# Regrouping 384 q and k channels from four tiles of 96 to three tiles of 128 in the first stage of a vision block

**Trace summary.** The page is one execution under the profiler, slowest core; times in us unless marked ns, Lnnn a source line. Parts: engine busy times, 40 slices in busy tenths (PEclk is TensorE's granted clock), DMA queues, the critical chain, the costliest instruction groups (busy, mean ns, idle before and its releaser), DMA issues. The chain is left out here.

```text
span 3560.1 us, 33915 instructions; the slowest of 8 cores (3526.5 to 3560.1 us)
## 1 busy us (share of the span) xinstructions
PE 2740.4 (77%) x8292; PEld 1255.0 (35%) x8328; DVE 3065.3 (86%) x3633; ACT 2416.9 (68%) x3378; POOL 1962.5 (55%) x1367
## 2 busy tenths in 40 slices
PE   6999999738999996888762288777667767676768
PEld 2444444414545543332220022243212344444322
DVE  5999999968888882899993499999788999999968
ACT  4888878615555554788772387788667888888743
POOL 4666666514444444677661377689415655555654
PEclk9888888759888898898875699999879999999989
DMA  3122121023334432464323800000300000000038
GB/s 92 54 58 63 58 56 55 23 71 91 98 89 96 99 92 64 131 166 133 104 87 57 163 23 13 12 14 14 108 21 10 7 8 7 8 7 7 32 90 217
DMA packets 173514, 231.25 MB, mean 65 GB/s; under 512 B 37765, under 2 KB 84357, under 8 KB 171114
## 3 DMA queue, kind: packets, MB, share of 16 engines
q1 hardware_dynamic: 173322, 229.08, 25.3%
HBM read 125.24 MB, written 103.78 MB: 64 GB/s over the span
## 5 line engine op out<-in xcount | busy, mean ns | idle before, releaser
L2149 POOL TENSOR_TENSOR d_hc<-d_h,d_hc 128x512 f32<-128x512 f32 (+2 forms) x384 | 625.8, 1630 | 413.1 <-DVE d_h L2201 373.9
L2201 DVE TENSOR_TENSOR_SCAN d_h<-d_da,d_h,d_b_ps 128x512 f32<-128x512 f32 x680 | 840.7, 1267 | 12.8 <-issue 5.5
L2271 ACT ACTIVATE d_da<-d_dt,d_zero,d_a 128x512 f32<-128x512 f32 x704 | 515.8, 807 | 0.4
L2187 DVE TENSOR_TENSOR d_b_ps<-d_b_ps,d_du 128x1024 f32<-128x1024 f32 x352 | 425.8, 1210 | 63.6 <-PE d_b_ps L2349 52.9
L2389 PE MATMUL d_y_ps<-d_hc,d_ident 128*128 128x256 f32 (+1 forms) x1280 | 470.8, 492 | 10.3 <-POOL d_hc L2149 8.1
L348 DVE SCALAR_TENSOR_TENSOR a_acc_ps<-a_raw,a_wdw,a_acc_ps 96x512 f32<-96x512 f32 x693 | 461.5, 744 | 0.0
L641 PE MATMUL a_qkv_ps<-a_x,a_wqkv 96*96 96x512 f32 x768 | 422.0, 695 | 0.0
L2335 PE MATMUL d_raw_ps<-d_dts,d_w_dt 128*64 128x512 f32 (+1 forms) x480 | 205.0, 658 | 240.2 <-ACT d_dt L2262 134.2
L306 POOL TENSOR_TENSOR a_qc<-a_qc,a_prod 96x512 f32<-96x512 f32 x231 | 293.3, 1270 | 144.1 <-ACT a_prod L526 126.5
L2349 PE MATMUL d_b_ps<-d_bcs,d_sel 128*64 128x512 bf16 (+1 forms) x930 | 225.1, 400 | 141.2 <-DVE d_h L2201 138.3
L2130 POOL TENSOR_TENSOR d_du<-d_dt,d_u 128x512 f32<-128x512 f32 x176 | 248.4, 1411 | 141.0 <-ACT d_dt L2262 90.2
(11 more groups left out here) (228 smaller groups left out, 5341.8 us busy)
## 6 DMA issues: line engine op xcount, KB each, us to landing
b_raw<-v SPq DMA_DIRECT2D x64, 288.0 KB, 6.1
a_x_in<-in_x SPq DMA_DIRECT2D x32, 384.0 KB, 3.9
x<-a_x SPq DMA_DIRECT2D x32, 384.0 KB, 3.0
v<-a_v_raw SPq DMA_DIRECT2D x32, 384.0 KB, 4.4
b_x<-x SPq DMA_DIRECT2D x32, 384.0 KB, 5.2
x<-b_x SPq DMA_DIRECT2D x32, 384.0 KB, 3.2
y<-b_y SPq DMA_DIRECT2D x32, 384.0 KB, 2.8
c_y<-y SPq DMA_DIRECT2D x32, 384.0 KB
```

What stands on the lines that cost most here:

```text
L2149: nc.gpsimd.tensor_tensor(c, states, c, ALU.mult).then_inc(hc_ready, 1)
L2187: nc.vector.tensor_tensor(b_ps[:, n], b_ps[:, n], du[x.p][:].unsqueeze(1).broadcast_to([LANES, 2, UNIT]), ALU.mult).then_inc(dbu_ready, 1)
L2201: nc.vector.tensor_tensor_scan(x.run(h[x.p][:, n]), x.run(da[x.p][:, n]), x.run(b_ps[:, n]), initial, ALU.mult, ALU.add).then_inc(scanned, 1)
L2271: nc.scalar.activation(da[x.p][:, n], dt[x.n % DT_DEPTH][:], ACT.Exp, scale=a[:, o:o + 1], bias=zero[:, 0:1]).then_inc(da_ready, 1)
```

**Starting point.**

| | us |
|---|---|
| time, median of 3 runs | 3542.41 |
| lowest, highest run | 3533.37, 3561.0 |
| profiled execution, its own time | 3561.94 |
| span of the page (core 4, the slowest) | 3560.1 |
| spans of cores 0 to 3 | 3526.5, 3536.3, 3540.0, 3534.4 |
| spans of cores 4 to 7 | 3560.1, 3552.3, 3543.0, 3550.3 |

**Task.**

```python
# x: [B, 192, 128, 128] per image; HEADS = 6, 32 channels each
x1  = layernorm(xf, g1, b1)                              # over the 192 channels
qkv = conv2d(conv2d(x1, w_qkv), w_dw, padding=1, groups=3 * c)   # 1x1 to 576, then depthwise 3x3
q, k, v = jnp.split(qkv, 3, axis=1)
q = l2norm(q.reshape(b, HEADS, cp, hw))
k = l2norm(k.reshape(b, HEADS, cp, hw))
attn = jnp.einsum('bhcn,bhdn->bhcd', q, k) * temp        # 32 x 32 per head
attn = conv2d(attn, w_head, padding=1)
attn = jax.nn.softmax(attn, axis=-1)
out = jnp.einsum('bhcd,bhdn->bhcn', attn, v).reshape(b, c, h, w)
```

**Change tried.** q and k, 384 channels in a row, are laid out as three tiles of 128 partitions: tile 0 is q 0 to 127, tile 1 is q 128 to 191 and k 0 to 63, tile 2 is k 64 to 191. v stays in two tiles of 96. VectorE convolves tiles 1 and 2; tile 0 is convolved by ScalarE, which makes eight products (taps 1 to 8), and GpSimd, which makes the first tap itself with a `tensor_scalar` and then does eight additions. TensorE projects five tiles for each chunk instead of six, and transposes 12 pieces of 128 x 128 instead of 16 of 96 x 128, one image row in each round, alternating between two PSUM banks. The gram's operands are cut out of the turned rows at channels 0 to 95 and 96 to 191. The squares of k are taken over 64 and 128 partitions. The work of v, of the layer norm and of the gram stays.

```diff
-        VTAPS, PTAPS, PSUMS, TURNS = 27, 9, 8, 4
+        VTAPS, PTAPS, PSUMS, TURNS, TILES = 18, 8, 9, 4, 5
...
-        raw = [sb(f"raw{p}", [P, 4, ROWS + 2, WW + 2]) for p in range(2)]
+        raw = [sb(f"raw{p}", [Q, 3, ROWS + 2, WW + 2]) for p in range(2)]
...
-        qkt = sb("qkt", [128, ROWS, 2, 2, P])
+        qkt = sb("qkt", [128, ROWS, 2, C])
...
-        turn_ps = ps("turn_ps", [128, 2, 2, P])
+        turn_ps = [ps(f"turn_ps{i}", [128, 3, Q]) for i in range(2)]
-        acc_ps = [ps(f"acc_ps{h}", [P, ROWS, WW]) for h in range(3)]
+        acc_ps = [ps(f"acc_ps{h}", [Q, ROWS, WW]) for h in range(2)]
...
             def add(k, t):
-                pool.wait_ge(prod_ready, k.c * PTAPS + t + 1)
-                if t == 1:
-                    if k.c >= 2:
-                        pool.wait_ge(turned, (k.c - 1) * TURNS)
-                    first = prod[(k.c * PTAPS) % PRODS][:]
-                else:
-                    pool.wait_ge(add_seq, k.c * PSUMS + t - 1)
-                    first = qc[k.p][:, 1]
-                nc.gpsimd.tensor_tensor(qc[k.p][:, 1], first, prod[(k.c * PTAPS + t) % PRODS][:], ALU.add).then_inc(add_seq, 1)
+                if t:
+                    pool.wait_ge(add_seq, k.c * PSUMS + t)
+                    pool.wait_ge(prod_ready, k.c * PTAPS + t)
+                    ins = nc.gpsimd.tensor_tensor(qk[k.p][:, 0], qk[k.p][:, 0], prod[(k.c * PTAPS + t - 1) % PRODS][:], ALU.add)
+                else:
+                    pool.wait_ge(raw_ready, k.c + 1)
+                    if k.c >= 2:
+                        pool.wait_ge(turned, (k.c - 1) * TURNS)
+                    ins = nc.gpsimd.tensor_scalar(qk[k.p][:, 0], raw[k.p][:, 0, 0:ROWS, 0:WW], wdw[:, 0, 0:1], None, ALU.mult)
+                ins.then_inc(add_seq, 1)
...
             def conv(k, lo, hi):
-                tiles = ((2, kc[k.p][:, 0]), (3, kc[k.p][:, 1]), (0, qc[k.p][:, 0]))
                 for t in range(lo, hi):
                     dy, dx = TAPS[t]
-                    for n, (src, out) in enumerate(tiles):
+                    for n, src in enumerate((1, 2)):
...
-                            dve.wait_ge(conv_seq, k.c * VTAPS + 3 * (t - 1) + n + 1)
+                            dve.wait_ge(conv_seq, k.c * VTAPS + 2 * (t - 1) + n + 1)
...
-                products(0, 1)
                 if k.back(1).is_real:
                     square(k.back(1))
                 if newer.is_convolved:
                     rows_above(newer)
-                turned_rows(0, 0)
+                products(1, 2)
+                turned_row(0)
                 take(0)
-                products(1, 2)
+                products(2, 3)
+                turned_row(1)
                 take(1)
-                products(2, 3)
-                turned_rows(0, 1)
+                products(3, 4)
                 if k.back(1).is_real:
                     deviation(k.back(1))
                 take(2)
-                products(3, 4)
+                products(4, 5)
+                turned_row(2)
+                products(5, 6)
                 take(3)
-                turned_rows(1, 0)
-                products(4, 6)
+                turned_row(3)
+                products(6, 7)
                 take(4)
-                turned_rows(1, 1)
-                products(6, 7)
-                take(5)
                 products(7, 9)
                 if oldest.is_convolved:
                     square_k(oldest)
...
-            def turn(k, i, of_k):
-                if of_k or i:
-                    pe.wait_ge(conv_seq, (k.c + 1) * VTAPS)
-                else:
-                    pe.wait_ge(add_seq, (k.c + 1) * PSUMS)
-                    pe.wait_ge(conv_seq, (k.c + 1) * VTAPS)
-                pe.wait_ge(turn_evac, k.c * TURNS + 2 * i + of_k)
-                source = kc if of_k else qc
-                for r in range(2):
-                    for h in range(2):
-                        last = nc.tensor.transpose(turn_ps[:, r, h], source[k.p][:, h, 2 * i + r], ident[:])
+            def turn(k, r):
+                pe.wait_ge(add_seq, (k.c + 1) * PSUMS)
+                pe.wait_ge(conv_seq, (k.c + 1) * VTAPS)
+                n = k.c * TURNS + r
+                if n >= 2:
+                    pe.wait_ge(turn_evac, n - 1)
+                for t in range(3):
+                    last = nc.tensor.transpose(turn_ps[n % 2][:, t], qk[k.p][:, t, r], ident[:])
                 last.then_inc(turned, 1)
...
-                        last = nc.tensor.matmul(gram_ps[:, h], qkt[:, r, h, 0], qkt[:, r, h],
+                        half = slice(h * P, (h + 1) * P)
+                        last = nc.tensor.matmul(gram_ps[:, h], qkt[:, r, 0, half], qkt[:, r, :, half],
...
-                turn_rows(0, 0)
-                project(0, 1)
-                turn_rows(0, 1)
+                turn_row(0)
+                project(0)
+                turn_row(1)
+                project(1)
                 if k.back(1).is_real:
                     variance(k.back(1))
-                project(2, 3)
-                turn_rows(1, 0)
+                project(2)
+                turn_row(2)
+                project(3)
+                turn_row(3)
                 project(4)
-                turn_rows(1, 1)
-                project(5)
                 if oldest.is_convolved:
                     gram(oldest)
                 if k.is_real:
```

More of the change, by code:

```diff
@@ L84, in sem @@
             return sems[-1]
-        PRODS = 6
+        PRODS, Q = 6, 128
         mean_w = sb("mean_w", [P, P])
-        ones = sb("ones", [P, P])
-        ident = sb("ident", [P, P])
+        ones = sb("ones", [Q, P])
+        ident = sb("ident", [Q, Q])
         ln_gb = sb("ln_gb", [P, 2, 2])
         wqkv = sb("wqkv", [P, 2, 3 * C])
-        wdw = sb("wdw", [P, 6, 9])
-        qkv_bias = sb("qkv_bias", [P, 6])
+        wdw = sb("wdw", [Q, 3, 9])
+        qkv_bias = sb("qkv_bias", [Q, 5])
         wproj = sb("wproj", [P, 2, C])
@@ L99, in attention_statistics @@
         head_conv = sb("head_conv", [P, 2, 3, C])
-        consts = sb("consts", [P, 2])
+        consts = sb("consts", [Q, 2])
         x_sum = sb("x_sum", [P, NPX])
@@ L108, in attention_statistics @@
         x1 = [sb(f"x1{p}", [P, 2, NPX]) for p in range(2)]
-        raw = [sb(f"raw{p}", [P, 4, ROWS + 2, WW + 2]) for p in range(2)]
+        raw = [sb(f"raw{p}", [Q, 3, ROWS + 2, WW + 2]) for p in range(2)]
         v_raw = [sb(f"v_raw{p}", [P, 2, NPX]) for p in range(2)]
[L111 to L118, removed]
-        qkt = sb("qkt", [128, ROWS, 2, 2, P])
+        zeros = sb("zeros", [Q, WW])
+        prod = [sb(f"prod{i}", [Q, ROWS, WW]) for i in range(PRODS)]
+        qk = [sb(f"qk{p}", [Q, 3, ROWS, WW]) for p in range(2)]
+        k_squares = sb("k_squares", [Q, ROWS, WW])
+        k_sums = sb("k_sums", [Q, 2, CHUNKS + 1])
+        k_sum = sb("k_sum", [Q, 2])
+        qkt = sb("qkt", [128, ROWS, 2, C])
         gs = sb("gs", [P, 2, HD])
         dq = sb("dq", [P, 2, P])
-        dk = sb("dk", [P, 2, P])
+        dk = sb("dk", [Q, C])
         nq = sb("nq", [P, 2])
@@ L135, in attention_statistics @@
         stat_ps = ps("stat_ps", [P, NPX])
-        turn_ps = ps("turn_ps", [128, 2, 2, P])
-        qkv_ps = [ps(f"qkv_ps{p}", [P, NPX]) for p in range(2)]
-        acc_ps = [ps(f"acc_ps{h}", [P, ROWS, WW]) for h in range(3)]
+        turn_ps = [ps(f"turn_ps{i}", [128, 3, Q]) for i in range(2)]
+        qkv_ps = [ps(f"qkv_ps{p}", [Q, NPX]) for p in range(2)]
+        acc_ps = [ps(f"acc_ps{h}", [Q, ROWS, WW]) for h in range(2)]
         gram_ps = ps("gram_ps", [P, 2, 2 * P])
         nk_ps = stat_ps[:, 0:2 * P].rearrange("p (h d) -> p h d", h=2)
-        conv_ps = turn_ps[0:P, 0, 0, 0:2 * HD].rearrange("p (h d) -> p h d", h=2)
-        mt_ps = qkv_ps[0][:, 0:2 * C].rearrange("p (h d) -> p h d", h=2)
+        conv_ps = turn_ps[0][0:P, 0, 0:2 * HD].rearrange("p (h d) -> p h d", h=2)
+        mt_ps = qkv_ps[0][0:P, 0:2 * C].rearrange("p (h d) -> p h d", h=2)
         w_loaded = sem("w_loaded")
@@ L210, in store_v @@
             def store_v(k):
-                sp.wait_ge(qkv_evac, k.q * 6 + 6)
+                sp.wait_ge(qkv_evac, k.q * TILES + TILES)
                 px = bass.ds((k.s * ROWS + 1) * WW, NPX)
@@ L250, in _ @@
                 for h in range(2):
-                    sp.dma_start(vv[0, :, h, row * WW:(row + 1) * WW], zeros[:]).then_inc(border_zero, DMA)
+                    sp.dma_start(vv[0, :, h, row * WW:(row + 1) * WW], zeros[0:P]).then_inc(border_zero, DMA)
             image(0, False)
@@ L266, in _ @@
             nc.gpsimd.memset(s_pad[:], 0.0)
+            nc.gpsimd.memset(k_sums[:], 0.0)
             nc.gpsimd.memset(attn_bd[:], 0.0)
@@ L311, in step @@
                     pool.wait_ge(prod_ready, k.back(3).c * PTAPS)
+                    pool.wait_ge(add_seq, (k.back(3).c - 1) * PSUMS + 1)
                     clear(raw[0][:, :, 2:3, 1:WW + 1])
@@ L317, in step @@
                 if k.back(3).is_convolved:
-                    for t in range(1, 9):
```

(93 more changed lines are left out.)

10 lines of the change are left out of this document (5 added, 5 removed).

**Forecast.** TensorE was to bound the first stage at about 17.5 us a chunk, plus 0.5 us waiting for GpSimd's last addition: 18.0 us. Over 32 chunks, 32 x 2.3 = 74 us saved gave 3467 us, between 3425 and 3505.

**After the run.** The kernel now needs 4.1% less time.

| | before | after |
|---|---|---|
| undisturbed runs, us | 3533.4, 3542.4, 3561.0 | 3390.8, 3400.5 |
| ratio, 95% interval | 1 | 0.9592 [0.9551, 0.9633] |
| page: span of the slowest core, us | 3560.1 | 3388.9 |
| first instruction of stage two, core 0, us | 726.9 | 577.3 |
| one chunk of the first stage, us | 20.21 | 15.71 |

A forecast was written before the change was run, and what follows sets the result against it.

The forecast's parts named there:

- The direction: Whole kernel: faster by over 1% at chance 0.87, within 1% 0.09, slower by over 1% 0.04.
- VectorE sets the chunk of the first stage: First stage before the change: VectorE busy 595 to 599 of 600 us, a chunk taking 20.3 us.
- nine of 27 taps go: VectorE, first stage: the change takes 6.0 us of a chunk from it, leaving about 14.2.
- VectorE, ScalarE and GpSimd end near 14 to 15 us: First-stage chunk after the change: VectorE about 14.2 us, ScalarE about 14.7, GpSimd about 14; none binds.
- the bound behind VectorE: First stage after the change: TensorE becomes the bound at about 17.5 us a chunk.
- TensorE's work, 13.7 us of a chunk at full clock: First stage: TensorE's 15.5 us of a chunk loses 1.8 for four projection instructions, leaving 13.7.
- a granted clock of 0.81: TensorE, first stage: core 4's stage-two clock turns 13.7 us of a chunk into 17.0.
- 3% idle time: TensorE, first stage: busy for 97%, as core 4 in stage two, so 17.0 us becomes about 17.5.
- 0.5 us for a late addition: First stage: the first turning waits for GpSimd's last addition, adding 0.5 us to a chunk.
- The way to be slower that the prediction feared: First stage: GpSimd's first tap over a padded window takes several microseconds, turnings wait; chunk 21 us, time 3565 us.

**Why the prediction was wrong.**

The direction and the reading of the kernel before were right. The prediction said that VectorE sets the chunk of the first stage, that nine of 27 taps go, that operations on 128 partitions cost what those on 96 do, and that VectorE, ScalarE and GpSimd end near 14 to 15 us. VectorE had been busy for all of a chunk of 20.21 us; with nine more taps given back to VectorE in the changed kernel it was busy for all of 21.48 us, and the kernel took 1.0132 of the time before.

The step that failed is the bound behind VectorE. The prediction took TensorE's work, 13.7 us of a chunk at full clock, divided it by a granted clock of 0.81, added 3% idle time and 0.5 us for a late addition, and had 18.0 us. Measured were 15.71 us. Two terms are wrong in it, in opposite directions:

1. The clock. It was read from core 4 of one execution, whose windows show 0.81 in stage two and 0.82 in stage one. Only core 5 was like it. Core 0 had 0.90 in stage one of the same execution, and its row for stage two, which the prediction did not use, shows TensorE busy for 89% at 1.00:

```profile
core 0: us, PE busy (x) PEld busy (x) DVE busy (x) ACT busy (x) POOL busy (x), PEclk, DMA share, GB/s
...
1050.00:1150.00 100.00, 88.87 (x300) 48.38 (x299) 89.71 (x129) 62.39 (x81) 47.05 (x34) 1.00 0.43 104
```

   After the change all eight cores show 1.00 from 200 to 500 us, in the first stage. With a sixth projection put back, TensorE was busy for 300 of 300 us on the slowest core and still at 1.00. A low figure, which six of the eight cores did not show, was taken for what a full TensorE gets. This term alone put the chunk 3.3 us too high (17.0 against 13.7).
2. The bound. At full clock the prediction's own sum would give 13.7/0.97 + 0.5 = 14.6 us, which is too low. TensorE's list is 14.2 us (15.95 us with it full, less 1.72 for the added projection), and it isn't what sets the chunk: those 1.72 us of added matmuls lengthened it by only 0.24. What sets it is a ring: centring on VectorE, 10.66 us of ScalarE's list from the square to the copy of the last turned row, gram and mean on TensorE, the next centring. A ScalarE product put inside that stretch cost 0.71 us a chunk; the same product behind it cost nothing. The prediction had compared only the engines' lists and let the longest one set the chunk; here no list does, as all four engines are idle for 7 to 10% of it.

The main cause of the outcome, then: VectorE's 27 taps held a chunk at 20.21 us; once they are 18 the ring holds it at 15.71, and 33 steps of 4.50 us are 148 us of the 145 to 150 measured. The steps between show what each part carries:

| kernel | chunk, us | step |
|---|---|---|
| before | 20.21 | |
| before, with VectorE's nine taps left out and nothing else | 18.34 in the mean (17.70 at full clock) | 1.87 |
| the changed kernel with one bank for turned rows | 17.02 | 1.32 |
| the changed kernel | 15.71 | 1.31 |

VectorE's relief is necessary, as the gain is gone with its taps back, but alone it is worth 1.87 us. The rest comes from a shorter ring: one projection, one eviction and one product fewer, a shorter row copy, another order of the lists, and turned rows that need not wait for their bank. Of these only the second bank was tried apart; how the 1.32 us divide among the others is open, and 0.64 of them are the half-speed stretches that the kernel with the taps left out has in nine or ten of 25 chunks. The prediction named the second bank nowhere, though it is worth 1.31 us a chunk, about 35 us in all (with one bank the kernel took 0.9690 of the time before instead of 0.9592). The Trainium skill (Perfetto Trace Analysis, Matmul Optimizations) asks that all eight PSUM banks be put to use; the change does so with the bank that the third sum on VectorE gave up, and this measurement agrees.

The way to be slower that the prediction feared, a first tap on GpSimd of several microseconds, did not come: it takes 1.56 us. The 0.5 us added for the wait of the first turning for GpSimd's last addition is a cost that the runs do not show. TensorE does wait 1.13 us for it, but off the ring: 1.72 us of matmuls put into that wait cost 0.24.

**What to carry to other kernels.**

When a change takes the bound away from one engine, do not stop at the next largest sum of busy time: follow the waits around one step until they close, and add up the segments, each engine's list counted from the instruction that the ring releases to the one that releases the next. An operation costs its time only inside that stretch, so in a ring its place in the engine's order matters more than the engine's load. And take TensorE's clock from all cores of the profile, not from the slowest alone: here two cores showed 0.81 in a stage in which the other six showed 1.00.

**What the runs showed of the hardware.**

**TensorE's clock.** In the kernel before, core 0 drops to half speed (1.2 GHz) after some waits. Its timeline:

```profile
384.69 0.87 PE L622 MATMUL a_turn_ps<-a_ident,a_qc 96*128 96x96 f32 x4 [3.79 <-issue]
385.36 6.33 PE L641 MATMUL a_qkv_ps<-a_x,a_wqkv 96*96 96x512 f32 x8
```

After the wait of 3.79 us the eight projection instructions take 6.33 us instead of 3.60, and the granted clock from 385 to 390 us is 0.50. After waits of 2.37 us in the same kernel it drops once (5.30 us, at 304.22) and once not (3.60 us, at 324.43). After waits of 1.53 to 1.55 us, in the kernel with VectorE's taps left out, it drops in some chunks and not in others; with waits of 1.13 us, in the changed kernel, it never does in the windows shown. So removing the long waits also removed these drops; what decides after a wait of 1.5 to 2.4 us is open. They had cost nothing before, since VectorE was the bound. The Trainium skill (TensorE: Matmul & The Clock Gate, Part 1) tells of a half-rate state that TensorE falls into when idle; the drop after the wait of 3.79 us agrees. The same page advises to budget 13/16 of the full clock for sustained dense matmuls on all cores. Cores 4 and 5 before the change, at 0.81 in stage two, fit that. The other six in that stage, at 1.00 with TensorE busy for 88 to 89%, do not, nor do the eight cores after the change, at 1.00 in the first stage with TensorE busy for 92 to 93%, and here the measurement decides.

**VectorE and GpSimd in SBUF.** When nine taps were added to VectorE's list in the changed kernel, summed in a spare tile in SBUF while the others sum in PSUM, GpSimd's additions took 1772 ns in the mean instead of 1276, and the first of the spare taps, a `tensor_scalar`, 1877 ns instead of 739. The other eight spare taps took 751 ns, hardly more than the 742 of a tap that sums in PSUM. One of the first spare taps on core 0 starts at 366.20, while a GpSimd addition runs from 366.13 to 367.40, and ends at 368.08, 0.68 us after it; GpSimd's next operation, begun at 367.38, takes 2.12 us instead of 1.56. The Trainium skill (SBUF — State Buffer, Who interferes with whom) says that a VectorE instruction with two SBUF inputs contends with a GpSimd instruction that reads SBUF, that one with a single SBUF input does not unless it runs in a two-port mode, and that `tensor_scalar` can enter such a mode. The trace agrees: the slow first spare tap is a `tensor_scalar` from SBUF to SBUF, the other eight have two SBUF inputs, and the taps that sum in PSUM leave GpSimd's additions at 1276 ns. The two kinds of spare tap were not tried apart. In this kernel the sums kept in PSUM are what lets GpSimd work beside VectorE.
